# Feed-forward ahead of the mixer, with part of the mixer's preparation beside it

**Profiler page.** The page is one execution under the profiler, slowest core; times in us unless marked ns, Lnnn a source line. Parts: engine busy times, 40 slices in busy tenths (PEclk is TensorE's granted clock), DMA queues, the critical chain, the costliest instruction groups (busy, mean ns, idle before and its releaser), DMA issues. The chain is left out here.

```text
span 1486.9 us, 27692 instructions
## 1 busy us (share of the span) xinstructions
PE 1424.6 (96%) x9432; PEld 1198.3 (81%) x9432; DVE 1237.1 (83%) x2380; ACT 1126.7 (76%) x2020; POOL 1064.4 (72%) x731
## 2 busy tenths in 40 slices
PE   6679999999999999999999988999999999999998
PEld 5557877878788788778787767999998989989988
DVE  6899999999999999999999982567677676776662
ACT  5689999999999999999999974566564555645542
POOL 4379999999999999999999995635263352634550
PEclk9999999999999999999999998999999999999999
DMA  4223232332323232323323222201002010020011
GB/s 145 71 93 122 72 121 79 103 105 93 107 97 109 67 133 74 110 91 100 107 93 107 75 75 90 68 1 47 23 1 67 0 38 29 0 81 0 1 58 42
DMA packets 50160, 107.63 MB, mean 72 GB/s; under 512 B 13248, under 2 KB 25792, under 8 KB 48448
## 3 DMA queue, kind: packets, MB, share of 16 engines
q1 hardware_dynamic: 50048, 106.21, 22.0%
HBM read 101.47 MB, written 4.72 MB: 71 GB/s over the span
## 5 line engine op out<-in xcount | busy, mean ns | idle before, releaser
L1438 DVE TENSOR_TENSOR mlp_hlo<-mlp_h,mlp_hhi 128x512 fp32r<-128x512 f32 x192 | 218.1, 1138 | 175.8 <-ACT mlp_hhi L1370 175.6
L1365 ACT ACTIVATE mlp_h<-mlp_p,mlp_b1c 128x512 f32<-128x512 f32 x192 | 131.9, 687 | 202.8 <-PE mlp_p L501 197.0
L687 POOL TENSOR_TENSOR mix_dec<-mix_dec,gmat 128x768 f32<-128x768 f32 x151 | 278.1, 1856 | 10.4 <-ACT mix_dec L884 6.8
L517 DVE SCALAR_TENSOR_TENSOR xt<-mix_pab,conv,xt 128x1020 f32<-128x1020 f32 x186 | 236.2, 1270 | 12.7 <-ACT xt L856 9.2
L1331 PE MATMUL mlp_p<-mlp_w2hi,mlp_hhi 128*128 128x256 f32 x768 | 218.4, 284 | 2.6 <-DVE acc L1497 2.6
L1333 PE MATMUL mlp_p<-mlp_w2hi,mlp_hlo 128*128 128x256 f32 x768 | 216.3, 282 | 0.0
L1012 DVE SCALAR_TENSOR_TENSOR mix_dec<-srow,tokpar,mix_floor 128x128 f32<-128x128 f32 (+1 forms) x688 | 214.2, 373 | 1.9 <-PE mix_py L778 1.9
L1332 PE MATMUL mlp_p<-mlp_w2lo,mlp_hhi 128*128 128x256 f32 x768 | 215.8, 281 | 0.0
L501 PE MATMUL mix_pab<-xhi,whi 128*128 128x512 f32 x496 | 206.0, 415 | 2.0 <-DVE xt L517 0.2
L501 PE MATMUL mix_pab<-xlo,whi 128*128 128x512 f32 x496 | 196.5, 396 | 0.0
L501 PE MATMUL mix_pab<-xhi,wlo 128*128 128x512 f32 x496 | 196.5, 396 | 0.0
(11 more groups left out here) (141 smaller groups left out, 3646.6 us busy)
## 6 DMA issues: line engine op xcount, KB each, us to landing
srow<-cs_rows SPq DMA_DIRECT2D x128, 512.0 KB, 4.6
wraw<-w_xz SPq DMA_DIRECT2D x32, 256.0 KB, 5.1
w1raw<-w SPq DMA_DIRECT2D x6, 1028.0 KB, 4.8
mlp_w2raw<-w SPq DMA_DIRECT2D x6, 1024.0 KB, 6.7
mix_oraw<-w_out SPq DMA_DIRECT2D x16, 257.0 KB, 2.7
prep_hid<-hidden SPq DMA_DIRECT2D x4, 512.0 KB, 6.5
xn_rows<-prep_hid SPq DMA_DIRECT2D x4, 512.0 KB, 2.9
mlp_res<-xn_rows SPq DMA_DIRECT2D x1, 2048.0 KB, 10.8
```

The lines of the kernel that those rows point to most:

```text
L517: return dve.scalar_tensor_tensor(d[:, :, k:SEQ], s[:, :, 0:SEQ - k], weight, d[:, :, k:SEQ], ALU.mult, ALU.add)
L687: pool.tensor_tensor(d, d, g, ALU.mult).then_inc(pool_g_done, 1)
L1438: dve.tensor_tensor(hlo[:, j, :], h[:, j % 4, :], hhi[:, j, :].bitcast(F32), ALU.subtract).then_inc(hlo_done, 1)
```

**Timings so far.**

| | us |
|---|---|
| median of 3 runs | 1489.83 |
| the runs | 1497.07, 1489.83, 1489.76 |
| span of the profiled execution | 1486.9 |
| TensorE busy | 1424.6 (96%) |
| VectorE busy | 1237.1 (83%) |
| ScalarE busy | 1126.7 (76%) |
| GpSimd busy | 1064.4 (72%) |

**Reference program.**

```python
xn = layernorm(x)
x = x + mixer(xn) + ffn(xn)

def mixer(u):
    z, xbc, dt = split(u @ W_in)                 # 4096, 4096 + 256, 64
    xs, B, C = split(silu(causal_conv1d(xbc, 4 taps)))
    dt = softplus(dt + dt_bias); cs = cumsum(dt * A)
    # with the sequence as one chunk: y_i = sum_{j<=i} (C_i . B_j) exp(cs_i - cs_j) dt_j xs_j
    y = (ssd(xs, dt, B, C) + D * xs) * silu(z)
    return (y * rsqrt(mean(y * y) + eps) * norm_w) @ W_out

def ffn(v):
    for i in range(6):
        v = gelu(v @ W1[i].T + B1[i]) @ W2[i].T + B2[i] + v
        if i < 5: v = layernorm(v) * G[i] + Bn[i]
    return v
```

**Change tried.** The feed-forward is placed between `prepare` and `mix`. `xhi` and `xlo` are saved in device memory ahead of it and brought back in its last layer. The first layer's `W1` is loaded and split in `prepare`. The feed-forward's result plus the input is stored in device memory and added in the mixer at the end, which now writes the output. Beside the feed-forward, in steps of five hidden tiles from the eighth on, one unit for each of the 32 tiles is made: the split of the x and z weights (units 1 to 31), every second time the scaled and split `W_out`, and the finished decay operands of the last of four token blocks. They are stored in device memory, and the mixer loads them ready made. The mixer makes the operands of three blocks; GpSimd makes all six of the products with `gmat`. Loops over layers are unrolled.

```diff
+BG_BLOCK = NB - 1
+BG_FROM = 8
+BG_SLOTS = 5
...
-        mlp(nc, hidden, xn_dram, w1, w2, b2, ln_g, ln_b, ln_cols, ident, xhi, xlo, acc, out,
-            w1raw, w1_in, meansq, tiled)
...
+            mlp(nc, hidden, dram, w1, w2, b2, ln_g, ln_b, ln_cols, w_xz, w_out, ident, xhi, xlo,
+                gmat, tokpar, first, tiled)
+        mix(nc, dram, conv_par, d_par, ident, xhi, xlo, gmat, tokpar, xt0, zt0, stages, out, tiled)
 # prepare: ScalarE (GpSimd subtracts after its softplus work)
+                for j in (2 * b, 2 * b + 1):
+                    hj = slice(j * P, (j + 1) * P)
+                    act.copy(first.hi[:, :, hj], w1tiles[:, :, hj]).then_inc(first.hi_done, 1)
 # mix: SyncE
+            load_rows(sp, dram.cs, srow, srow_in, 0, 0)
+            load_w(1)
...
+            load_units(0)
...
+                    for b in range(COMPUTED):
+
+                        sp.wait_ge(dec_done, SPB * (COMPUTED * c + b + 1))
+                        load_rows(sp, dram.cs, srow, srow_in, c + 1, b)
...
+                            load_w(c + 2)
+                if c:
+
+                    sp.wait_ge(y_done, SPB * NB * c)
+                    load_units(c)
 # mix: TensorE
-                u = SPB * b + s
-                if u in DVE_G:
-                    pe.wait_ge(dve_g_done, len(DVE_G) * t.c + DVE_G.index(u) + 1)
+                if b < COMPUTED:
+                    pe.wait_ge(g_done, SPB * (COMPUTED * t.c + b) + s + 1)
                 else:
-                    pe.wait_ge(pool_g_done, len(POOL_G) * t.c + POOL_G.index(u) + 1)
+                    pe.wait_ge(units_in, 16 * (t.c + 1))
 # mix: order of GpSimd
                 times_g(c, 1, 0)
+                times_g(c, 1, 1)
+                low(c - 1, 2)
                 times_g(c, 2, 0)
-                low(c - 1, 2)
+                add_square(c - 1, 2)
+                low(c - 1, 3)
                 times_g(c, 2, 1)
-                times_g(c, 3, 0)
-                add_square(c - 1, 2)
-                w_lo(c + 2)
-                o_lo(c)
-                low(c - 1, 3)
-                times_g(c, 3, 1)
 # mix: order of ScalarE
-                scale_o(c + 1)
...
-                decays(c, 3, 0)
-                decays(c, 3, 1)
                 silu_x(c + 1, 0)
-                w_hi(c + 2)
                 copy_tokens(c, 3)
-                o_hi(c)
 # mix: order of VectorE
-                exponents(c - 1, 3, 0)
-                times_g(c - 1, 1, 1)
-                exponents(c - 1, 3, 1)
 # mix: VectorE, the last rows
+            def finish(k):
+                dve.wait_ge(o_added, 2 * NB * (PAIRS - 1) + k + 1)
+                for t in (2 * k, 2 * k + 1):
+                    dve.scalar_tensor_tensor(acc[:, t, :], acc[:, t, :], rms[:, t:t + 1], fin[:, t, :],
+                                             ALU.mult, ALU.add).then_inc(out_rows, 1)
 # mlp
+        def background(m):
+
+            k, phase = (m - BG_FROM) // BG_SLOTS, (m - BG_FROM) % BG_SLOTS
+            return (k, phase) if 0 <= k < NCT else (-1, -1)
 # mlp: SyncE
+            for i, half in enumerate((xhi, xlo)):
+                sp.dma_start(dram.xs[i], half[:].bitcast(F32)).then_inc(x_saved, 16)
...
+                if phase == 1 and k >= 1:
+                    store_split(splits(k) - 1, dram.wsplit[k])
...
+                if phase == 3 and k % 2:
+                    store_split(splits(k), dram.osplit[k // 2])
...
+                if phase == 4:
+                    for s in range(SPB):
+                        sp.wait_ge(bg_g_done, SPB * k + s + 1)
+                        sp.dma_start(dram.decs[k][:, s * HPT * LW:(s + 1) * HPT * LW],
...
+            for b in range(NB):
+                cols = slice(b * BLK, (b + 1) * BLK)
+                sp.wait_ge(first_done, KH * (NB * (NL - 1) + b + 1))
+                for i, half in enumerate((xhi, xlo)):
+                    sp.dma_start(half[:, :, cols].bitcast(F32), dram.xs[i][:, :, cols]).then_inc(x_back, 16)
...
+            sp.wait_ge(x_back, 32 * NB)
+            sp.wait_ge(fin_out, 16 * NB)
 # mlp: GpSimd
+                if phase == 0 and k >= 1:
+                    split_low(splits(k) - 1, wraw[:], lambda a: a)
+                if phase == 2 and k % 2:
+                    split_low(splits(k), oraw[:, :, 0:DM],
+                              lambda a: a.rearrange("p (e d) -> p e d", e=2))
+                if phase == 3:
+                    times_g(k, 0)
+                if phase == 4:
+                    times_g(k, 1)
 # mlp: ScalarE
+            def split_w(k):
+                n = splits(k) - 1
+                act.wait_ge(wraw_in, 16 * k)
+                wait_past(act, split_out, 32 * n)
+                act.copy(bhi[:], wraw[:]).then_inc(bhi_done, 1)
+
+            def split_o(k):
+                n, q = splits(k), k // 2
+                act.wait_ge(oraw_in, 16 * (q + 1))
+                for e in range(2):
+                    act.activation(oraw[:, e, 0:DM], oraw[:, e, 0:DM], ACT.Identity,
+                                   scale=oraw[:, e, DM:DM + 1]).then_inc(scaled_o, 1)
+                act.wait_ge(scaled_o, 2 * (q + 1))
+                wait_past(act, split_out, 32 * n)
+                act.copy(bhi[:].rearrange("p (e d) -> p e d", e=2), oraw[:, :, 0:DM]
+                         ).then_inc(bhi_done, 1)
+
+            def decays(k, s):
+                act.wait_ge(bg_arg_done, SPB * k + s + 1)
+                d = unit[:, s].rearrange("p h i -> p (h i)")
+                act.activation(d, d, ACT.Exp, scale=-1.0).then_inc(bg_dec_done, 1)
 # mlp: ScalarE, behind the hidden tile of each step
+                k, phase = background(m)
+                if phase == 0 and k >= 1:
+                    split_w(k)
+                if phase == 2:
+                    if k % 2:
+                        split_o(k)
+                    for s in range(SPB):
+                        decays(k, s)
 # mlp: VectorE, at the end of each step
+                k, phase = background(m)
+                if phase == 0:
+                    exponents(k, 0)
+                if phase == 1:
+                    exponents(k, 1)
```

More of the change, by code:

```diff
@@ L73, in build @@
         xlo = sb("xlo", [P, KD, TOK], F32R)
[L74 to L104, removed]
@@ L137, in prepare @@
         ones = sb("ones", [P, SEQ])
+        wraw = sb("wraw", [P, 2 * KD * P])
+        whi = sb("whi", [P, 2 * KD, P], F32R)
+        wlo = sb("wlo", [P, 2 * KD, P], F32R)
+        conv = sb("conv", [P, TAPS + 1])
+        w1tiles = first.raw[:, 0:KD * HID].rearrange("p (k m) -> p k m", k=KD)
         tiny = sb("tiny", [P, 1])
@@ L241, in _ @@
                                    ).then_inc(softplus_done, 1)
+            for j in range(KH):
+                pool.wait_ge(first.hi_done, j + 1)
+                hj = slice(j * P, (j + 1) * P)
+                pool.tensor_tensor(first.lo[:, :, hj], w1tiles[:, :, hj],
+                                   first.hi[:, :, hj].bitcast(F32),
+                                   ALU.subtract).then_inc(first.split, 1)
             for b in range(NB):
@@ L1129, in mlp @@
         mhalf = sb("mhalf2", [P, TPB])
-        hidt = sb("hidt", [P, TPB, DM])
-        mhalf16 = sb("mhalf16", [P, TILES])
-        rms = sb("rms", [P, TILES])
+        srow = sb("srow", [P, 2, HPT, BLK])
+        unit = sb("unit", [P, SPB, HPT, LW])
+        wraw = sb("wraw", [P, 2 * KD * P])
+        oraw = sb("oraw", [P, 2, DM + 1])
+        bhi = sb("bhi", [P, 2 * KD * P], F32R)
+        blo = sb("blo", [P, 2 * KD * P], F32R)
+        hidt = [w2raw[:, i * TPB:(i + 1) * TPB, :] for i in range(2)]
         p1 = [ps(f"p1{i}") for i in range(2)]
@@ L1172, in mlp, with slots @@
+        bhi_done = sem("bg_hi_done")
+        blo_done = sem("bg_lo_done")
+        split_out = sem("bg_split_out")
+        bg_arg_done = sem("bg_arg_done")
+        bg_dec_done = sem("bg_dec_done")
+        bg_g_done = sem("bg_g_done")
+        unit_out = [sem(f"bg_unit_out{i}") for i in range(SPB)]
         block = ctx.enter_context(nc.Block())
         w1tiles = w1raw[:, 0:KD * HID].rearrange("p (k m) -> p k m", k=KD)
-        def layers(eng, body):
-            body(0, True, False)
-            with eng.Fori(1, NL - 1) as l:
-                body(l, False, False)
-            body(NL - 1, False, True)
+        def slots(step):
+            for m in range(NL * NB * KH):
+                n, j = m // KH, m % KH
+                step(m, n // NB, n % NB, j)
@@ L1184, in _, with splits, before, store_split @@
+        def background(m):
+            k, phase = (m - BG_FROM) // BG_SLOTS, (m - BG_FROM) % BG_SLOTS
+            return (k, phase) if 0 <= k < NCT else (-1, -1)
+        def splits(k):
+            return k + k // 2
+        def before(l, b):
+            if b == 0:
+                return (l - 1, NB - 1) if l else None
+            return (l, b - 1) if l < NL - 1 else None
         @block.sync
         def _(sp):
+            def store_split(n, dst):
+                sp.wait_ge(blo_done, n + 1)
```

(103 more changed lines are left out.)

611 lines of the change are left out of this document (306 added, 305 removed).

**Estimate beforehand.** The prediction took TensorE to bound mixer and feed-forward. It summed 1490 - 14 (mixer) + 18 (feed-forward) + 9 (passages) = 1503 us and predicted 1502 us, range 1478 to 1530 us.

**After the run.** Slower: a run takes 24.3% more time than it did.

| | before | after |
|---|---|---|
| median, us | 1491.93 | 1854.97 |
| runs, us | 1489.76 to 1497.07 | 1853.67 to 1856.85 |
| time of the profiled execution | not taken | 1856.85 |
| its span | 1486.9 | 1855.1 |

The kernel became slower by a factor of 1.243, 95% interval 1.239 to 1.246. The prediction was 1502 us, with 1530 us as its upper end.

The account below looks back on a forecast made before the run.

Parts of the forecast that it names:

- TensorE sets the time, so only its waits can be won: Mixer and feed-forward: TensorE is nearly always busy and keeps its matmuls; only its mixer waits can go, -14 us.
- The mixer's other engines become slack, so the mixer can only gain: Mixer: VectorE, GpSimd and ScalarE lose one block's operand work and all weight splits; gain 17 us at most, -14 taken.
- The units meet a feed-forward with room: +18 us: Feed-forward: idle ScalarE takes the moved work in bursts; about 1 us stall in each of 16 odd units, +18 us.
- The cover of 6.5 us: Feed-forward: TensorE's two banks for the first product cover about 6.5 us while ScalarE is away for 7.4 us.
- The passages: +9 us: Between stages: mixer drain moves to the end, mixer starts behind store, barrier and loads, earlier fill falls away; net +9 us.
- The other side: Feed-forward: no table loads or covered stalls keep TensorE's pace; full mixer gain, about 1478 us; over 0.5% faster given 0.25.

Follow-up runs that it names:

- its control: Kernel after with the two transposes of the normalised rows sharing one PSUM bank, the second one hidden tile later, the freed bank unused: 1877.4 us.

**Why the prediction was wrong.**

The kernel took 1855 us where 1502 was predicted, because of two costs of which one was not foreseen at all and the other was put at a twelfth of its size. The decay operands and weight splits made beside the feed-forward cost 214 us: with two of 32 of these units made the kernel took 1640.9 us. And GpSimd's new order in the mixer, which the prediction did not foresee, cost 127 us: with its sixth product moved ahead of one square and one subtraction the kernel took 1727.9 us. With both edits it took 1514.6 us.

**TensorE sets the time, so only its waits can be won.** Right for what could be won, and it is why nothing could make up for the loss. With the order mended the mixer took 799.5 us against 812.2 before: the 14 us that were predicted, measured as 12.7.

**The mixer's other engines become slack, so the mixer can only gain.** This step failed. It read slack off busy times and did not follow the order in which each engine works. The last product of block 2 had moved behind a square and a second low part, and one product had come from VectorE to GpSimd. TensorE does not start the z projections before it. TensorE waited 100.1 us in 32 places for GpSimd's products. GpSimd was busy 70% of the time, VectorE 74%, and a tile took about 29.3 us (930.4 us over nearly 32 tiles) instead of about 25.5, in a cycle that went from the x projections through ScalarE and GpSimd to the outputs and back. With the one product moved back ahead the mixer took 799.7 us. How much the product taken from VectorE adds was not tried; the order alone explains all of the loss.

**The units meet a feed-forward with room: +18 us.** The sign was right, the size wrong by twelve. The sum priced only ScalarE: 7.4 us away from the Gelu in an odd unit, against 6.5 us of work that TensorE has in its two banks. It put what the units bring to VectorE and GpSimd at nothing. That is the step that failed: with ScalarE's whole part of the units cut to almost nothing the kernel got only 49 us faster. Without VectorE's exponents it got 57 us faster, and without GpSimd's products 54.

One thing that the sum had no term for is shown: VectorE's steps get longer while GpSimd works. Four exponent steps took 6.40 us beside GpSimd's residual sums, and a subtraction of 128x512 took 2.12 us beside a GpSimd product and 0.69 us without one. With GpSimd's products of the units cut away the exponents fell from 738 to 631 ns in the mean, and with one operand in PSUM they were never longer than 482 ns, where the form on SBUF alone had steps of 2492 ns. The Trainium skill says in "SBUF — State Buffer", section "Who interferes with whom", that VectorE and GpSimd share a pair of ports to SBUF: an instruction of VectorE in a two-port mode contends with one of GpSimd, and the one that issues second is blocked for the whole of the first; and one of VectorE with two SBUF inputs contends with one of GpSimd that reads SBUF. The trace shows no ports, but what it shows in these steps agrees.

For the exponents this lengthening is not the main price, though. With them freed of it 256 steps took 88.0 us instead of 166.6, and the kernel only got 15 us faster than its control. Nor does a long step cost time wherever it stands: in the kernel before, the subtractions behind the Gelu averaged 1138 ns, more than the 1000 ns after, and TensorE was busy 548.7 of 552 us. VectorE's busy time in the feed-forward rose from 372 to 535 us, but that sum by itself does not tell what TensorE loses.

**The cover of 6.5 us.** The prediction let ScalarE's burst use up the whole cover, as if ScalarE started on time and nothing else held it. In one stall of the trace ScalarE had first waited 4.43 us for rows that VectorE delivered late, and did its burst after that, and TensorE stood 5.62 us; in 19 other places TensorE waited, 88.8 us in all, for the sums that free the accumulators, and VectorE makes these behind its exponents and behind the low parts that need the Gelu. So delays of several engines meet in one chain: taking out the exponents gave 57 us, the table loads 35, both 119. The decay half of a unit alone cost 178 us, the weight splits alone 34. Both halves keep all the traffic with device memory, which so carries 34 us at most. How the 178 us divide further among the engines stays open: the single cuts don't add up, and no cut shows one carrier.

**The clock was left out.** After a stall of 5.62 us TensorE's matmuls of 512 columns took 0.63 instead of 0.40 us. The granted clock of the feed-forward was 0.88 on average (1.00 before), and the same 3520 or so matmuls kept TensorE busy 613.6 instead of 548.7 us. So 65 of the 226 us that the feed-forward lost are matmuls at the lower level (1.2 GHz against 2.4). The mixer's loss has such a part too: its granted clock was 0.96, and 5284 matmuls kept TensorE busy 802.9 us, against 759.1 us for 5256 before; with the order mended the clock was 1.00 again. Stalls were priced at their length, and cost more.

**The passages: +9 us.** The prediction took 9 us for what lies between and behind the stages and for the start. Right in kind, too small: with only two units and the order mended it came to +24.6 us between and behind the stages and +2.7 us at the start. In the kernel after, TensorE had its last matmul of the feed-forward at 872 us and its first projection of the mixer at 884 us, behind the store, the barrier and the loads; the granted clock from 862 to 895 us was 0.76, and in the last 30 us it was 0.77.

**The other side.** The case for a faster kernel, that the stalls would be covered and the time 1478 us, failed by the passages even where almost all the stalls of the feed-forward were gone: 1514.6 us. The table loads that it hoped away are there, 1283 ns each.

**What to carry to other kernels.**

Before work is moved to an engine with idle time, write down what the engines run at the same moment, and price it on every engine that it touches. Where VectorE and GpSimd both work on SBUF alone, don't take their idle times as independent: 256 added steps took VectorE 173 us, and at their median of 341 ns would have taken 87. But test what such long steps cost before blaming them; here the kernel in which they were short again was only 15 us faster than its control. When work is taken out of a loop, follow the order that is left on each engine to the instruction for which the bound engine waits; one product behind a square and a subtraction cost 127 us. And when TensorE is full, the most that any relief can give is its idle time (the mended mixer gained 12.7 us), while its stalls cost their own length and, in this kernel, 65 us more for the matmuls at the lower clock.

**What the runs showed of the hardware.**

- An exponent step on VectorE with one operand in PSUM was not lengthened by GpSimd (330 to 482 ns over 256 steps of two sizes), while the form on SBUF alone ranged from 271 to 2492 ns. A `tensor_scalar` of 128x512 that reads PSUM took 793 to 805 ns in the feed-forward of the kernel after, a sum of 128x256 with one operand in PSUM 403 to 418 ns.
- Between Gelu and Exp each change took a table load of 1283 ns on ScalarE, and the next activation started right behind it (load at 421.33 us, exponential at 422.62 us).
- The unrolled feed-forward ran within 2% of the pace of the one with a loop (559.3 us with two units in it, against 550.4 us).
